# A graph layer on one core: the node update of 23 of 25 node tiles moved into the edge loop

### Which function is being tuned?

```python
up0, up1 = h0 @ W_up0, einsum(h1, W_up1)
r = silu(edge_rbf @ M1); r = silu(r @ M2); r = silu(r @ M3)
tpw = (r @ M4).reshape(-1, 4, C)                 # per edge
x0, x1 = up0[snd], up1[snd]                      # gather of 1 KB rows
m0e = tpw[:, 0] * x0 * sh0 + tpw[:, 3] * einsum('ecx,ex->ec', x1, sh1) * inv3
m1e = tpw[:, 1] * x0 * sh1 + tpw[:, 2] * x1 * sh0
msg0, msg1 = segment_sum(m0e, rcv), segment_sum(m1e, rcv)
A0, A1 = msg0 @ W_lin0, einsum(msg1, W_lin1)     # node update starts here
vv = sum(A1 * A1, -1)
B0 = w0*A0 + w1*A0*A0 + w2*vv + w3*A0**3 + w4*A0*vv
B1 = (v0 + v1*A0 + v2*A0*A0 + v3*vv)[..., None] * A1
o0, o1 = B0 @ WB0 + h0 @ Wsc0, einsum(B1, WB1) + einsum(h1, Wsc1)
n0, n1 = normalize over all nodes (mean and variance of o0, mean |o1|^2)
x = layernorm(x + concat(n0, n1))                # per node
```

### Which lines change?

Node tiles now cover 256 adjacent nodes (two blocks of 128, one on each half of the partitions), 25 of them. Because receivers are sorted, the sums of tile k are complete long before the loop ends. In rounds 26 to 48 of the 49 rounds, TensorE does the linear maps of tile k at the end of the round's first group and the map back at the end of its fourth; ScalarE copies and squares there; VectorE does the polynomial in nine parts, eight of them between the products of the second and third group. The last two tiles run after the loop. A further check on the inputs (sums complete in time) selects between the two edge paths. The linear maps write all 128 output partitions with zero-padded weights (pairs that accumulate) in place of two 64-column halves. To free a PSUM bank the three hidden layers share one bank, and the first layer of the next group waits for the third activation of the last. The squared length of `A1` moves from GpSimd to a VectorE reduction, and the sum of `o0` too. Both edge paths and `collect` sit in one block. The polynomial's `acc` lies in PSUM. The output stage handles 25 tiles, its loops are unrolled, and its residual for the vector part is three VectorE operations per pair of tiles where it was one; stores are one DMA where they were two. `rel` is kept as BF16.

```diff
-        self.pairs = 2 * (-(-nodes // (4 * P)))
-        self.half = self.pairs * P
+        self.tiles = -(-(nodes + REACH) // (2 * P))
+        self.half = self.tiles * P
         self.rows = 2 * self.half
-        self.second = nodes - self.half
         self.groups = SLOTS * (-(-edges // (GE * SLOTS)))
-        self.tiles = self.groups * TG
+        self.edge_tiles = self.groups * TG
         self.padded_edges = self.groups * GE
         self.dump = self.rows
         self.sum_rows = self.rows + P
+        self.rounds = self.groups // SLOTS
+        self.early = self.tiles - LATE
+        self.node_from = self.rounds - self.early
...
+def run_steps(engine, step, sz, extra):
+    last = sz.rounds - 1
+    for g in range(2 * SLOTS):
+        step(g // SLOTS, g % SLOTS, None)
+    with engine.Fori(2, sz.node_from) as i:
+        for u in range(SLOTS):
+            step(i, u, None)
+    for u in range(SLOTS):
+        step(sz.node_from, u, 0)
+    with engine.Fori(sz.node_from + 1, last) as i:
+        for u in range(SLOTS):
+            step(i, u, i - sz.node_from)
+    for u in range(SLOTS):
+        step(last, u, last - sz.node_from)
+    for g in range(sz.groups, sz.groups + extra):
+        step(g // SLOTS, g % SLOTS, None)
...
+        with nc.Block() as block:
+            node = NodeWork(nc, top, sz, x, sums, parts)
+            edges_near(nc, block, sz, up_dram, load_edges, idx, sh, rbf, loaded, parts, lane_row, rel, strip_at, base_i,
+                       misfit, sums, node)
+            edges_any(nc, block, sz, up_dram, sums_dram, dst_pt, dst_rows, load_edges, idx, sh, rbf, loaded, parts,
+                      lane_col, base_i, misfit, sums)
+            collect(nc, block, sz, sums_dram, identity, misfit, sums, node)
+        finish(nc, sz, x, sums, out, identity, fold_halves, parts, eps_col, node)
...
-        hid_ps = [ps(f"hid_ps{b}", [P, 4 * P]) for b in range(2)]
+        hid_ps = ps("hid_ps", [P, 4 * P])
+        tile_ps = ps("tile_ps", [P, J, P])
         tpw_ps = [ps(f"tpw_ps{b}", [P, 2, J, C]) for b in range(BANKS)]
+        late_ps = [tpw_ps[s][:, :, :, :].rearrange("p k j c -> p (k j c)").rearrange("p (j n) -> p j n", j=J)
+                   for s in range(2)]
...
-                at_least(pe, act2, g)
-                nc.tensor.matmul(hid_ps[u % 2][:, :], w_m1[:, :], rbf[u][:, :],
+                at_least(pe, act3, g)
+                rows = slice(32 * u, 32 * (u + 1))
+                nc.tensor.matmul(hid_ps[:, :], w_m1[rows, :], rbf[u],
                                  start=True, stop=True).then_inc(mm1, 1)
...
+                if k is not None and u == 0:
+                    pe.wait_ge(added, g - 1)
+                    at_least(pe, node.o_squared, k)
+                    node.linear(pe, k, 0, tile_ps)
+                if k is not None and u == SLOTS - 1:
+                    node.back(pe, k, 0, tile_ps)
...
+                run_steps(pe, step, sz, 2)
+                pe.wait_ge(added, G)
+                for k in range(sz.early, sz.tiles):
+                    pe.wait_ge(node.o_squared, k - 1)
+                    node.linear(pe, k, k % 2, late_ps[k % 2])
+                for k in range(sz.early, sz.tiles):
+                    node.back(pe, k, k % 2, late_ps[k % 2])
...
+                    node.take(act, k, 0, tile_ps, k)
+                if k is not None and u == SLOTS - 1:
+                    node.give(act, k, 0, tile_ps)
             with chosen(act):
                 silu(0, 0, 0)
                 silu(1, 0, 0)
                 silu(2, 0, 0)
-                run_steps(act, step, G, 1)
+                run_steps(act, step, sz, 1)
+                for k in range(sz.early, sz.tiles):
+                    node.take(act, k, k % 2, late_ps[k % 2], k - 1)
+                for k in range(sz.early, sz.tiles):
+                    node.give(act, k, k % 2, late_ps[k % 2])
...
+                if k is not None and u == 3:
+                    node.contract(dve, k, 0, acc, 8)
                 if here:
                     for b in range(BANKS):
                         products(g, i, u, b)
+                        if k is not None and u in (1, 2):
+                            node.contract(dve, k, 0, acc, BANKS * (u - 1) + b)
                     make_shift(g, u)
+                if k is not None and u == 0 and not (static and k == 0):
+                    node.add_up(dve, k - 1)
...
+                run_steps(dve, step, sz, 2)
+                node.add_up(dve, sz.early - 1)
+                for k in range(sz.early, sz.tiles):
+                    for part in range(9):
+                        node.contract(dve, k, k % 2, acc, part)
+                for k in range(sz.early, sz.tiles):
+                    node.add_up(dve, k)
...
+    def linear(self, pe, k, s, bank):
+        nc = self.nc
+        for j in range(J):
+            for h in range(2):
+                done = nc.tensor.matmul(bank[:, j, :], self.w_lin[:, (0, 1, 2, 1)[j], C - h * C:C - h * C + P],
+                                        self.sums[:, j // 2, bass.ds(k * (2 * P) + h * P, P)],
+                                        start=h == 0, stop=h == 1)
+        done.then_inc(self.a_done, 1)
+    def take(self, act, k, s, bank, before):
+        nc = self.nc
+        act.wait_ge(self.a_done, k + 1)
+        at_least(act, self.o_done, before)
+        nc.scalar.activation(self.a[s][:, :, :], bank[:, :, :], ACT.Copy).then_inc(self.a_out, 1)
+        at_least(act, self.o_squared, before)
+        nc.scalar.activation(self.a_sq[s][:, :, :], bank[:, 1:4, :], ACT.Square).then_inc(self.sq_done, 1)
+    def contract(self, dve, k, s, acc, part):
+        nc, step = self.nc, self.poly_step
+        a0, a1, vv = self.a[s][:, 0, :], self.a[s][:, 1:4, :], self.vv[s][:, :]
+        if part == 0:
+            at_least(dve, self.b_done, 2 * k)
+            dve.wait_ge(self.a_out, k + 1)
+            nc.vector.tensor_scalar(acc, a0, self.poly1[:, 2:3], self.poly1[:, 1:2], ALU.mult,
+                                    ALU.add).then_inc(step, 1)
+        if part == 1:
+            dve.wait_ge(step, 7 * k + 1)
+            nc.vector.tensor_tensor(acc, acc, a0, ALU.mult).then_inc(step, 1)
+            dve.wait_ge(self.sq_done, k + 1)
+            nc.vector.tensor_reduce(vv, self.a_sq[s][:, :, :].rearrange("p j n -> p n j"), AX.X,
+                                    ALU.add).then_inc(step, 1)
+        if part == 2:
+            dve.wait_ge(step, 7 * k + 3)
+            nc.vector.scalar_tensor_tensor(out=acc, in0=vv, scalar=self.poly1[:, 3:4], in1=acc, op0=ALU.mult,
+                                           op1=ALU.add).then_inc(step, 1)
+        if part == 3:
+            dve.wait_ge(step, 7 * k + 4)
+            nc.vector.scalar_tensor_tensor(out=self.b[s][:, 1:4, :], in0=acc.unsqueeze(1).to_broadcast([P, 3, P]),
+                                           scalar=self.poly1[:, 0:1], in1=a1, op0=ALU.add,
+                                           op1=ALU.mult).then_inc(self.b_done, 1)
+        if part == 4:
+            dve.wait_ge(self.b_done, 2 * k + 1)
+            nc.vector.tensor_scalar(acc, a0, self.poly0[:, 3:4], self.poly0[:, 1:2], ALU.mult,
+                                    ALU.add).then_inc(step, 1)
+        if part == 5:
+            dve.wait_ge(step, 7 * k + 5)
+            nc.vector.tensor_tensor(acc, acc, a0, ALU.mult).then_inc(step, 1)
+        if part == 6:
+            dve.wait_ge(step, 7 * k + 6)
+            nc.vector.scalar_tensor_tensor(out=acc, in0=vv, scalar=self.poly0[:, 4:5], in1=acc, op0=ALU.mult,
+                                           op1=ALU.add).then_inc(step, 1)
+        if part == 7:
+            dve.wait_ge(step, 7 * k + 7)
+            nc.vector.scalar_tensor_tensor(out=acc, in0=acc, scalar=self.poly0[:, 0:1], in1=a0, op0=ALU.add,
+                                           op1=ALU.mult).then_inc(self.acc_done, 1)
+        if part == 8:
+            dve.wait_ge(self.acc_done, k + 1)
+            nc.vector.scalar_tensor_tensor(out=self.b[s][:, 0, :], in0=vv, scalar=self.poly0[:, 2:3], in1=acc,
+                                           op0=ALU.mult, op1=ALU.add).then_inc(self.b_done, 1)
+    def back(self, pe, k, s, bank):
+        nc, here, b = self.nc, self.x[:, :, bass.ds(k * P, P)], self.b[s]
+        pe.wait_ge(self.b_done, 2 * k + 2)
+        nc.tensor.matmul(bank[:, 0, :], self.w_self[:, 0, :], here[:, 0, :], start=True, stop=False)
+        nc.tensor.matmul(bank[:, 0, :], self.w_back[:, 0, :], b[:, 0, :], start=False, stop=True)
+        nc.tensor.matmul(bank[:, 1:4, :], self.w_self[:, 1, :], here[:, 1:4, :], start=True, stop=False)
+        nc.tensor.matmul(bank[:, 1:4, :], self.w_back[:, 1, :], b[:, 1:4, :], start=False,
+                         stop=True).then_inc(self.o_done, 1)
+    def give(self, act, k, s, bank):
+        nc = self.nc
+        act.wait_ge(self.o_done, k + 1)
+        nc.scalar.activation(self.outputs(k), bank[:, :, :].rearrange("p (b e) n -> p b (e n)", b=2),
```

(149 more changed lines are left out.)

374 lines of the change are left out of this document (135 added, 239 removed).

### What did one profiled run look like?

The page is one execution under the profiler, slowest core; times in us unless marked ns, Lnnn a source line. Parts: engine busy times, 40 slices in busy tenths (PEclk is TensorE's granted clock), DMA queues, the critical chain, the costliest instruction groups (busy, mean ns, idle before and its releaser), DMA issues. The chain is left out here.

```text
span 2189.3 us, 52583 instructions
## 1 busy us (share of the span) xinstructions
PE 1837.3 (84%) x18582; PEld 1007.4 (46%) x18582; DVE 1484.7 (68%) x3549; ACT 551.5 (25%) x1092; POOL 1533.3 (70%) x1656
## 2 busy tenths in 40 slices
PE   5898888888888888888888888888888888887874
PEld 5444444444444444444444444444444444444553
DVE  3566767676766666666767676767676766666687
ACT  2222222222222222222222222222222222221567
POOL 2777777777777777777777777777777777776330
PEclk8899999999999999999999999999999999999895
DMA  8344444434443444443444434444444343443003
GB/s 295 108 114 114 113 115 113 114 112 115 113 114 112 114 113 115 113 113 113 114 114 113 114 112 115 113 114 112 114 113 115 112 114 113 115 113 93 3 1 125
DMA packets 162745, 245.64 MB, mean 112 GB/s; under 512 B 85776, under 2 KB 105872, under 8 KB 162704
## 3 DMA queue, kind: packets, MB, share of 16 engines
q0 software_dynamic: 75264, 205.62, 32.9%
q1 hardware_dynamic: 80368, 32.69, 5.8%
q10 hardware_dynamic: 7072, 6.82, 0.9%
HBM read 231.36 MB, written 13.63 MB: 112 GB/s over the span
## 5 line engine op out<-in xcount | busy, mean ns | idle before, releaser
L403 POOL DMA_INDIRECT near_X<-up_rows,idx x1568 | 1482.3, 945 | 520.1 <-issue 519.8
L571 DVE TENSOR_TENSOR near_prod<-near_tpw_ps,near_X 128x384 f32<-128x384 f32 x1568 | 793.8, 548 | 0.0
L567 DVE TENSOR_TENSOR near_prod<-near_tpw_ps,near_X 128x256 f32<-128x256 f32 x784 | 327.4, 418 | 602.2 <-DMA near_X<-up_rows,idx 600.6
L515 ACT ACTIVATE near_hid<-near_hid_ps 128x512 f32<-128x512 f32 x588 | 351.1, 597 | 1196.6 <-PE near_hid_ps L428 658.4
L459 PE MATMUL near_sum_ps<-near_prod,near_hot 128*24 128x256 f32 x3136 | 252.9, 394 | 275.6 <-DVE sums L581 275.6
L441 PE MATMUL near_tpw_ps<-table,near_hid 64*128 64x256 f32 x3136 | 454.9, 409 | 0.0
L441 PEld LDWEIGHTS near_tpw_ps<-table,near_hid 64*128 64x128 f32 x3136 | 276.6, 190 | 201.7 <-issue 155.6
L462 PE MATMUL near_sum_ps<-near_prod,near_hot 128*24 128x128 f32 x9408 | 344.6, 280 | 0.0
L462 PEld LDWEIGHTS near_sum_ps<-near_prod,near_hot 128*24 128x24 f32 x9408 | 283.2, 106 | 69.3 <-issue 4.7
L459 PEld LDWEIGHTS near_sum_ps<-near_prod,near_hot 128*24 128x24 f32 x3136 | 62.1, 101 | 496.3 <-issue 474.2
L428 PE MATMUL near_hid_ps<-near_hid,table 128*128 128x512 f32 x392 | 241.3, 700 | 1.4 <-ACT near_hid L515 1.4
(11 more groups left out here) (109 smaller groups left out, 692.6 us busy)
## 6 DMA issues: line engine op xcount, KB each, us to landing
near_X<-up_rows,idx POOLq DMA_INDIRECT x1568
rbf<-rbf_in_dram SPq DMA_DIRECT2D x196, 64.0 KB
x<-x_cm_dram SPq DMA_DIRECT2D x13, 512.0 KB, 11.1
up_rows<-up_sb ACTq DMA_DIRECT2D x26, 256.0 KB, 2.6
out_dram<-node_y SPq DMA_DIRECT2D x26, 256.0 KB, 2.3
idx<-src_idx_dram SPq DMA_DIRECT2D x196, 4.0 KB
sh<-sh_in_dram SPq DMA_DIRECT2D x196, 16.0 KB
table<-table_dram SPq DMA_DIRECT2D x1, 806.0 KB, 8.9
```

Of the source, the lines that this page charges most:

```text
L403: pool.indirect_dma_start(out=X[u][:, t, :], out_offset=None, in_=up_dram[:, :], in_offset=bass.IndirectOffsetOnAxis(ap=idx[u][:, t:t + 1] ...
L515: nc.scalar.activation(out[:, :], bank[:, :], ACT.Silu).then_inc((act1, act2, act3)[layer], 1)
L567: nc.vector.tensor_tensor(prod[u % 2][:, t, 0::7, :], tpw_ps[b][:, :, 0::3, :], X[u][:, t, 0:C].unsqueeze(2).to_broadcast([P, 2, 2, C]), A ...
L571: done = nc.vector.tensor_tensor(prod[u % 2][:, t, 1 + 3 * n:4 + 3 * n, :], tpw_ps[b][:, :, 1 + n:2 + n, :].to_broadcast([P, 2, 3, C]), x1 ...
```

### What were the times without the change?

| | us |
|---|---|
| time, median of 3 runs (2191.32 to 2192.67) | 2192.34 |
| the profiled execution's own time | 2191.1 |
| its span | 2189.3 |
| busy in the span: PE / PEld / DVE / ACT / POOL | 1837.3 / 1007.4 / 1484.7 / 551.5 / 1533.3 |
| edge loop: first gather at 55.74, last addition to `sums` at 2031.16 | 1975.4 |

### Did it help?

New time over old: 0.9662, so faster.

| | before | after |
|---|---|---|
| time, median (4 runs each) | 2191.83 us | 2117.62 us |
| lowest to highest | 2190.18 to 2192.67 | 2116.3 to 2118.68 |
| span of the profiled execution | 2189.3 us | 2114.4 us |

The ratio is 0.9662, with a 95% interval of 0.965 to 0.9674: 74 us faster. Forecast were 2138 us, in a range of 2120 to 2164.

What follows compares the result with a forecast made beforehand. The prediction took GpSimd's gathers to pace the edge loop, with TensorE nearly equal after the change. It summed 2192.3 - 77 + 15 + 9 = 2139 us, 2138 us with small terms, range 2120 to 2164.

Steps and rivals of the forecast that it cites:

- What paces the loop: Edge loop: GpSimd's gathers set the pace, 1.25 us each, 10.0 us per group of eight.
- The loop's growth: Edge loop: node work adds an estimated 0.4 us per round over 23 rounds, about 9 us in all.
- the time exposed behind it: After the loop: the exposed node update of 77 us goes; two late, unpipelined tiles bring back about 15 us.
- small terms: Whole kernel: what small terms may give, taking the sum from 2139 to 2138 us.
- The load: TensorE, per round: map back 2.6 us plus sixteen full-width linear-map passes 3.3 us, together put at 5.8 us.
- The map back: TensorE, per round: four matmul passes of 128 columns and four of 384, 2.6 us.
- The slack: TensorE in the edge loop: waits 1.4 us a group for VectorE, so 5.6 us free per round of four groups.
- the rest: Outside the loop: fewer block boundaries and one tile less save about 2 us; split residual gives back about 2 us.
- The strongest rival: Edge loop: node pieces break TensorE-VectorE lock step, over 3 us per round, 69 us, about 2200 us; slower given 0.04.

### Why the gain was forecast right in direction and too small

**The main cause.** The kernel is 74 us faster because 23 of 25 node tiles now run in time that the edge loop spent waiting for gathers. The loop took 1975.4 us before and 1975.3 us after; the stretch from its last addition to `sums` to the statistics over all nodes fell from 94.3 to 23.5 us. With the node work taken out of the loop again and all else kept, the loop stayed the same and the kernel took 2237.6 us: the move is worth 120 us, while the rest of the change by itself is a loss of 44 us against the kernel before. With only half the gathers, the changed kernel took 1891.9 us and the kernel before 1862.1 us: where the gathers do not set the pace, the same change loses 30 us.

The forecast was 2138 us, and 2117.6 us were measured. What paces the loop was forecast right. The loop's growth and the time exposed behind it were each 9 us off, and the small terms 4 us.

**Right: what paces the loop.** The forecast took GpSimd's gathers, 0.945 us with a 0.30 us gap each and eight per group of edges, for the pace at 10.0 us a group. The rounds of the changed kernel that hold node work take 40.0 us for four groups, and with half the gathers a round without node work fell to 33.3 us. The Trainium skill, "Perfetto Trace Analysis", section "Identifying the Most-Contended Engine", takes the engine with the highest occupancy for the bottleneck, but for TensorE it sets matmul busy time aside and goes by the share of peak FLOPs reached and by the busy share of the weight loads. The trace agrees: the matmuls' share alone would name TensorE (84% before), while GpSimd (70%) stands above VectorE (68%) and the weight loads (46%); the share of peak FLOPs was not worked out. The Trainium skill, "Perfetto Trace Analysis", section "What "DMA-bound" means", names the issuing engine's sequencer as a thing that can bind by itself. The trace agrees, with gathers 0.30 us apart on GpSimd while the DMA engines are busy for 0.40 of the time.

**Wrong: the loop grows by 9 us.** This step put TensorE's added load at 5.8 us per round (its own two terms, 2.6 and 3.3, give 5.9) against 5.6 us of slack. Both sides were off, and the loop did not grow.

The load: sixteen passes (matmul instructions as the profile lists them) of 128 columns were taken at 0.2 us each, a figure that stands in none of the rows named for it. After the change 32 of them take 3.84 us, 0.12 each, so the linear maps cost 1.9 us. The map back, put at 2.6, runs from 2018.70 to 2020.70 us, 2.0 us. Together they are 3.9 us; the halved-gather runs show 4.3 us with their side effects. The map back was over-estimated by taking busy time over count, 12.5 us for 52 passes: the listed times of its four groups of passes, 0.49 + 0.39 + 0.81 + 0.81 us, add up to 2.5 us, but each group starts before the one ahead of it has ended, and all are over in 2.0 us.

The slack: 5.6 us was TensorE's wait for VectorE, and it is all of TensorE's idle time, as it was busy for 688.75 of 800 us before. The room was larger, as the busy time itself shrank when TensorE was kept fed: with half the gathers it did a round in 33.3 us, so that 40.0 - 33.3 = 6.7 us were free. Its busy time per matmul fell from 95.6 to 92.8 ns, 3%, while its granted clock rose from 0.98 to 1.00, which by an estimate from these rows is about two thirds of it; the rest was not separated. Either correction alone removes the 9 us. Indeed with the linear maps done twice, a load near 5.8 us, the kernel took 2116.2 us, no longer than with them done once. Only with them done four times, 5.7 us more than once, did it take 2180.5 us.

**Wrong: what is exposed behind the loop.** The node update of the kernel before, 26 pairs of tiles at 2.97 us, was taken as 77 us. From its first linear maps to the statistics it took 87.0 us. The 2.97 us were a single interval: two pairs that follow one another at 2100.07 and 2103.42 us are 3.35 us apart, and four intervals around them (2097.06 to 2109.35 us) average 3.07, which makes 80 us. The other 7 us, by difference, are the filling and draining of a pipeline over four engines. The two late tiles were put at 15 us and took 15.9. Net, this stretch was forecast to shrink by 62 us and shrank by 70.8: 9 us of the gain were not seen.

**Wrong, small: the rest.** The output stage was to lose 2 us by its split residual, and fewer block boundaries and a tile less were to save 2. In fact the start and the output each became 2.0 us shorter, and the boundary between loop and node update stayed at 7 us. Which part of the smaller tile count, the fewer blocks, the single stores and the unrolled loops brings these 4 us was not tried. The three errors, 9 + 9 + 4 = 22 us, less the 1 us that the forecast had allowed for small terms, make up the 20 us between forecast and result within a microsecond.

**The strongest rival**, that the node pieces break the lock step of TensorE and VectorE and each round grows by 3 us, needs over 6.7 us of TensorE work per round. A growth of that size came only with the linear maps done four times, where a round took 43.0 us.

### What carries over to other kernels?

Work that only waits for a loop to end is best put into that loop when the loop is paced by something that the work does not use; what matters is the room on the engines that it does use. Idle time gives a first reading of that room, and here it was low: 5.6 us idle, 6.7 us free. Measure the room by thinning out the pacing operation: here half the gathers showed 33.3 us under a round of 40.0 us, and so how much work fits and when the move turns into a loss. Cost an exposed phase from its first to its last event and not by its cadence, and cost matmuls by the length of a stream of them in the timeline and not by a group's busy time over its count.

### What did the runs show of the hardware that was not expected?

Float32 passes of 128 columns that follow one another, each with a full 128x128 weight load, take 0.12 us each (32 in 3.84 us, at a granted clock of 1.00), though a pass is listed at 275 ns and a load at 192 ns. The node work did not lower the granted TensorE clock: it was 0.97 to 0.98 in loop stretches of the kernel before and 1.00 (the upper level, 2.4 GHz) in the node rounds after the change, with TensorE busy for 372 to 375 us of 400 where it had been 344 to 346. A gather's time on GpSimd stayed at 945 to 947 ns with or without the node's operations on VectorE, and with 114 or 73 GB/s of traffic.
